# Routing of the first seven batches placed among the steps of the attention stage, the last batch beside the weights' load

**Trace summary.** The page is one execution under the profiler, slowest core; times in us unless marked ns, Lnnn a source line. Parts: engine busy times, 40 slices in busy tenths (PEclk is TensorE's granted clock), DMA queues, the critical chain, the costliest instruction groups (busy, mean ns, idle before and its releaser), DMA issues.

```text
span 3411.7 us, 40891 instructions
## 1 busy us (share of the span) xinstructions
PE 2837.5 (83%) x13846; PEld 1715.1 (50%) x13846; DVE 2211.3 (65%) x3983; ACT 1540.7 (45%) x2263; POOL 1217.6 (36%) x705
## 2 busy tenths in 40 slices
PE   7768878887764699999853999967898896999999
PEld 3344544454452355555542666634444443666666
DVE  0698888889894666676453222225777775777776
ACT  2667667666661244454410111127777873111111
POOL 0899999999992111111014111001111100001000
PEclk9888888899866899999965999988999998999999
DMA  3011111111111745556260000010000002000000
GB/s 106 35 34 35 38 38 34 36 37 37 35 38 40 103 69 85 91 79 88 26 197 15 24 22 25 19 52 7 13 7 7 7 1 56 7 7 13 7 7 13
DMA packets 103068, 135.68 MB, mean 40 GB/s; under 512 B 13809, under 2 KB 76145, under 8 KB 101713
## 3 DMA queue, kind: packets, MB, share of 16 engines
q1 hardware_dynamic: 97504, 124.24, 16.5%
q0 software_dynamic: 5360, 8.82, 0.9%
HBM read 107.12 MB, written 25.91 MB: 39 GB/s over the span
## 4 chain that ended last, share of the span: by engine, by line
PE 59%; DVE 12%; issue 11%; ACT 8%; POOL 7%; DMA 2%; SPq 1%; DVEq 0%; ACTq 0%; POOLq 0%
PE PS L1348 7%; PE PS L2121 7%; PE PS L2139 6%; POOL Z L699 4%; PE PS L1368 4%; DVE Z L649 3%; PE PS L1709 3%; POOL Z L710 2%; PE PS L962 2%; PE PS L437 2%; PE PS L469 2%; PE PS L1758 2%; PE PS L919 2%; ACT Z L1862 2%; PE PS L889 2%
## 5 line engine op out<-in xcount | busy, mean ns | idle before, releaser
L699 POOL TENSOR_TENSOR Z<-Z 128x1024 f32<-128x1024 f32 x256 | 600.9, 2373 | 15.4 <-PE PS L469 15.3
L649 DVE TENSOR_TENSOR_SCAN Z<-PS,Z 128x1024 f32<-128x1024 f32 x256 | 583.1, 2279 | 14.8 <-ACT PS L581 14.8
L469 PE MATMUL PS<-Z 128*128 128x128 f32 x2048 | 328.6, 309 | 154.0 <-DVE Z L662 133.7
L469 PEld LDWEIGHTS PS<-Z 128*128 128x128 f32 x2048 | 267.8, 160 | 306.3 <-DVE Z L649 143.4
L581 ACT ACTIVATE PS<-Z 128x511 f32<-128x511 f32 x512 | 331.7, 682 | 89.3 <-DVE Z L649 88.6
L1053 ACT ACTIVATE Z<-PS 128x512 f32<-128x512 f32 x320 | 189.7, 597 | 264.0 <-PE PS L944 263.4
L710 POOL TENSOR_TENSOR Z<-Z 128x1024 f32<-128x1024 f32 x120 | 284.5, 2370 | 15.6 <-ACT Z L596 15.5
L2121 PE MATMUL PS<-Z 128*128 128x512 f32 x576 | 274.0, 601 | 17.7 <-DVE Z L2254 17.7
L437 PE MATMUL PS<-Z 128*128 128x512 f32 x512 | 255.4, 616 | 35.6 <-ACT Z L516 34.8
L2172 ACT ACTIVATE Z<-PS 128x512 f32<-128x512 f32 x144 | 85.9, 596 | 417.4 <-PE PS L2121 417.4
L1144 DVE TENSOR_REDUCE Z<-PS 128x1 f32<-128x512 f32 (+2 forms) x384 | 183.3, 507 | 129.9 <-PE PS L920 126.0
(11 more groups left out here) (270 smaller groups left out, 5005.0 us busy)
## 6 DMA issues: line engine op xcount, KB each, us to landing
Z<-rows_b SPq DMA_DIRECT2D x128, 256.0 KB, 3.1
Z<-scr SPq DMA_DIRECT2D x256, 128.0 KB, 7.1
scr<-Z SPq DMA_DIRECT2D x32, 384.0 KB, 2.9
Z<-in_L_ffn_expert_wv SPq DMA_DIRECT2D x4, 2048.0 KB, 16.7
rows_y<-Z SPq DMA_DIRECT2D x35, 128.0 KB, 1.7
Z<-in_L_attn_x SPq DMA_DIRECT2D x8, 512.0 KB, 9.0
Z<-in_L_ffn_expert_proj SPq DMA_DIRECT2D x4, 1024.0 KB, 14.3
rows_n<-Z SPq DMA_DIRECT2D x8, 512.0 KB, 14.3
```

The lines of the kernel that those rows point to most:

```text
L469: ins = e.transpose(o[:, c * 128:(c + 1) * 128], self.h(k, c // 2)[:, c % 2, i * 128:(i + 1) * 128], ident)
L649: e.tensor_tensor_scan(h, a, h, 0.0, ALU.mult, ALU.add).then_inc(s["scan"], 1)
L699: e.tensor_tensor(self.h(k, f), self.du[b % 2][:, 2 * f:2 * f + 2, :], b3(self.Bs[k % 2], 1, [128, 2, 512]), ALU.mult).then_inc(s["hin"], 1)
```

**Timings so far.**

| what | value |
| --- | --- |
| median of 3 runs | 3399.04 us (3398.07 to 3402.15) |
| the profiled execution | 3413.61 us |
| its span | 3411.7 us, mean granted clock of TensorE 0.912 |
| busy: TensorE, VectorE, ScalarE, GpSimd | 2837.5, 2211.3, 1540.7, 1217.6 us |

**Task.**

```python
def _L0_ffn_ref(x, ln1_w, ln1_b, ln2_w, ln2_b, conv_w, attn_w, proj_w, router_w, expert_wv, expert_proj):
    n_head = 16
    x = x + _attn(x, ln1_w, ln1_b, conv_w, attn_w, proj_w, n_head)
    x = x + _moe(x, ln2_w, ln2_b, router_w, expert_wv, expert_proj)
    return x

def _moe(x, ln_w, ln_b, router_w, expert_wv, expert_proj):   # C = 256, E = 4, Dff = 1024
    h = _layernorm(x, ln_w, ln_b)
    logits = h @ router_w
    expert_idx = jnp.argmax(logits, axis=-1)
    E = router_w.shape[-1]
    out = jnp.zeros_like(x)
    for e in range(E):
        gv = h @ expert_wv[e]
        gate_raw, value = jnp.split(gv, 2, axis=-1)
        y = gate_raw * jax.nn.sigmoid(gate_raw) * value @ expert_proj[e]
        out = out + jnp.where((expert_idx == e)[..., None], y, 0.0)
    return out
```

**Modification.** A new class `Route` holds what one batch needs to be routed, as 14 pieces, `AT` giving the step of the attention at which each piece stands. For the first seven batches the pieces are put into stage B's list of steps, two groups of heads after the batch's own have ended; their normalized rows lie in `yf`, the transposed ones in `hp`, both buffers of the attention, with waits where they are used again. The transposes, the logits and the counts take their places in the ring of two PSUM banks. The normalizing and the copies of the transposes are done by ScalarE, where VectorE did them. In the list, `back` and `backed` stand one step later. The setup (router weights, constants, zeroed lists) stands at the start of stage B. Stage C routes the last batch alone, with the loads of `expert_wv` issued ahead of its rows' store, and those of `expert_proj` once its list places are there; the counts of a batch take 6 products in place of 14.

```diff
...
+class Route:
...
+    NE, REG = 4, 33 * 128
+    AT = (0, 1, 2, 3, 5, 6, 8, 10, 17, 18, 20, 22, 24, 26)
+    PIECES = len(AT)
+    def __init__(self, m, ar, stage):
+        self.m, self.b, NE = m, stage, self.NE
...
+        self.rt = ar.take([4, 4])
+        self.zero = ar.take([132]).bitcast(I32)
+        self.sb, self.nb = take_stats(ar), ar.take([4])
...
+    def sp(self, e):
+        m, d, s = self.m, self.m.d, self.s
+        e.dma_start(self.wr, d["L0_ffn_router_w"].rearrange("(k p) m -> p k m", p=128)).then_inc(s["d_r"], 16)
+        e.dma_start(self.upf, d["upper"]).then_inc(s["d_r"], 16)
+        e.dma_start(self.tab, d["tab"]).then_inc(s["d_r"], 16)
+        e.wait_ge(s["zero"], 1)
+        e.dma_start(self.lists.rearrange("(p n) o -> p (n o)", p=128), self.zero).then_inc(s["d_l"], 16)
+    def sp_steps(self, e):
+        s = self.s
+        def route(b, p):
+            if p == 4:
+                e.wait_ge(s["nt"], b + 1)
+                e.dma_start(self.rows_n[512 * b:512 * (b + 1)].rearrange("(i p) c -> p i c", p=128),
+                            self.nt[b]).then_inc(s["d_rows"], 16)
+        return route
+    def pe_steps(self, e):
+        m, s, ring, uses, prod = self.m, self.s, self.b.ring, self.b.uses, self.s["prod"]
+        def bank(*step):
+            r = uses[step]
+            e.wait_ge(*ring.done(r - 2))
+            return ring.buf(r)
+        def route(b, p):
+            if p == 4:
+                e.wait_ge(s["nt"], b + 1)
+                for kb in range(2):
+                    o = bank("route", b, 4, kb)
+                    for i in range(4):
+                        ins = e.transpose(o[:, i * 128:(i + 1) * 128], self.nt[b][:, i, kb * 128:(kb + 1) * 128], m.ident)
+                    ins.then_inc(prod, 1)
+            elif p == 6:
+                for kb in range(2):
+                    e.wait_ge(*ring.done(uses["route", b, 4, kb]))
+                e.wait_ge(s["d_r"], 48)
+                o = bank("route", b, 6)
+                for i in range(4):
+                    for k in range(2):
+                        ins = e.matmul(o[:, 4 * i:4 * i + 4], self.h2[b][:, k, i * 128:(i + 1) * 128], self.wr[:, k, :],
+                                       start=k == 0, stop=k == 1)
+                ins.then_inc(prod, 1)
+            elif p == 8:
+                o = bank("route", b, 8)
+                e.wait_ge(s["ob"], b + 1)
+                oh = self.ohb[:, 4 * b:4 * b + 4, :].rearrange(FLAT)
+                e.matmul(o[:, 0:16], self.upper, oh, start=True, stop=False)
+                e.matmul(o[:, 16:20], self.onesb, oh[:, 12:16], start=False, stop=False)
+                e.matmul(o[:, 4:16], self.onesb, oh[:, 0:12], start=False, stop=False)
+                for i in range(2, 5):
+                    ins = e.matmul(o[:, 4 * i:20], self.onesb, oh[:, 0:20 - 4 * i], start=False, stop=i == 4)
+                ins.then_inc(prod, 1)
+        return route
+    def act_steps(self, e):
+        m, s, ring, uses, vec = self.m, self.s, self.b.ring, self.b.uses, self.m.vec
+        def route(b, p):
+            s6, mv, r = self.sb
+            if p == 1:
+                e.wait_ge(s["moments"], b + 1)
+                act_rstd(e, m, m.own["act"], self.sb).then_inc(s["rstd"], 1)
+            elif p == 3:
+                e.wait_ge(s["nb"], b + 1)
+                if b < NB - 1:
+                    e.wait_ge(self.b.s["pj"], 2 * (b + 1))
+                for i in range(4):
+                    ins = e.activation(self.nt[b][:, i, :], m.R2[:, 4 * b + i, :], ACT.Identity, bias=self.nb[:, i:i + 1],
+                                       scale=r[:, i:i + 1])
+                ins.then_inc(s["nt"], 1)
+            elif p == 5:
+                if b < NB - 1:
+                    e.wait_ge(self.b.s["hc"], min(b + 4, NB) + 1)
+                for kb in range(2):
+                    u = uses["route", b, 4, kb]
+                    e.wait_ge(*self.b.made["route", b, 4, kb])
+                    e.activation(self.h2[b][:, kb, :], ring.buf(u), ACT.Identity, bias=vec["ln2b"][:, kb:kb + 1],
+                                 scale=vec["ln2w"][:, kb:kb + 1]).then_inc(*ring.over(u))
+        return route
+    def dve(self, e):
+        s, own = self.s, self.m.own["dve"]
+        e.memset(self.zero, 0).then_inc(s["zero"], 1)
+        e.wait_ge(s["d_r"], 48)
+        e.tensor_copy(self.upper, self.upf)
+        e.memset(self.onesb, 1.0)
+        e.memset(self.run, 0.0).then_inc(*own.tick())
+        self.run_set = own.now()
+        e.tensor_copy(self.ids, self.tab[:, 76:108]).then_inc(s["ready"], 1)
+    def dve_steps(self, e):
+        m, s, own, ring, uses = self.m, self.s, self.m.own["dve"], self.b.ring, self.b.uses
+        lg, gt, eq, a, ebase = self.lg, self.gt, self.eq, self.rt, self.tab[:, 67:75]
+        def route(b, p):
+            o, shape = self.oh[:, 4 * b:4 * b + 4, :], [128, 4, 4, 4]
+            row, col = lg.unsqueeze(2).to_broadcast(shape), lg.unsqueeze(3).to_broadcast(shape)
+            if p == 0:
+                if b < NB - 1:
+                    e.wait_ge(self.b.s["end"], self.b.end_use["project", b, 1] + 1)
+                if b:
+                    e.wait_ge(s["nt"], b)
+                dve_stats(e, own, lambda i: m.R2[:, 4 * b + i, :], self.sb).then_inc(s["moments"], 1)
+            elif p == 2:
+                s6, mv, r = self.sb
+                e.wait_ge(s["rstd"], b + 1)
+                e.scalar_tensor_tensor(self.nb, mv[:, :, 0], -1.0, r, ALU.mult, ALU.mult).then_inc(s["nb"], 1)
+            elif p == 7:
+                u = uses["route", b, 6]
+                e.wait_ge(*self.b.made["route", b, 6])
+                e.tensor_copy(lg.rearrange(FLAT), ring.buf(u)[:, 0:16]).then_inc(*ring.over(u))
+                e.wait_ge(*ring.done(u))
+                e.tensor_tensor(eq, row, col, ALU.is_equal).then_inc(*own.tick())
+                equal = own.now()
+                e.tensor_tensor(gt, row, col, ALU.is_gt)
+                e.wait_ge(*equal)
+                e.tensor_tensor(eq, eq, m.tri[:, 0:4, 0:4].unsqueeze(1).to_broadcast(shape), ALU.mult).then_inc(*own.tick())
+                e.wait_ge(*own.now())
+                e.tensor_tensor(gt, gt, eq, ALU.add).then_inc(*own.tick())
+                e.wait_ge(*own.now())
+                e.tensor_reduce(o.rearrange(FLAT), gt.rearrange("p a b c -> p (a b) c"), AX.X, ALU.add).then_inc(*own.tick())
+                e.wait_ge(*own.now())
+                e.tensor_scalar(o.rearrange(FLAT), o.rearrange(FLAT), 1.0, None, ALU.is_lt).then_inc(*own.tick())
+                e.wait_ge(*own.now())
+                e.tensor_copy(self.ohb[:, 4 * b:4 * b + 4, :], o).then_inc(s["ob"], 1)
+            elif p == 9:
+                u = uses["route", b, 8]
+                bk = ring.buf(u)
+                e.wait_ge(*self.b.made["route", b, 8])
+                e.wait_ge(*self.run_set)
+                e.tensor_tensor(a, bk[:, 0:16].rearrange("p (i e) -> p i e", e=4), b3(self.run, 1, [128, 4, 4]),
+                                ALU.add).then_inc(*own.tick())
+                e.wait_ge(*own.now())
+                e.tensor_tensor(a, a, b3(ebase[:, 0:4], 1, [128, 4, 4]), ALU.add).then_inc(*own.tick())
+                based = own.now()
+                e.tensor_tensor(self.run, self.run, bk[:, 16:20], ALU.add).then_inc(*ring.over(u))
+                self.run_set = ring.done(u)
+                e.wait_ge(*based)
+                e.tensor_tensor(a, a, o, ALU.mult).then_inc(*own.tick())
+                e.wait_ge(*own.now())
+                e.tensor_reduce(self.pos[:, 4 * b:4 * b + 4], a, AX.X, ALU.add).then_inc(*own.tick())
+                e.wait_ge(*own.now())
+                e.tensor_copy(self.posi[:, 4 * b:4 * b + 4], self.pos[:, 4 * b:4 * b + 4]).then_inc(s["posi"], 1)
+        return route
+    def pool_steps(self, e):
+        m, s = self.m, self.s
+        def route(b, p):
+            if p < 10:
+                return
+            if p == 10:
+                e.wait_ge(s["posi"], b + 1)
+                if b == 0:
+                    e.wait_ge(s["ready"], 1)
+                    e.wait_ge(s["d_l"], 16)
+            c = 4 * b + p - 10
+            e.indirect_dma_start(self.lists, bass.IndirectOffsetOnAxis(ap=self.posi[:, c:c + 1], axis=0),
+                                 self.ids[:, c:c + 1], None).then_inc(m.d_lists, 16)
+        return route
...
-    USES = 12
     LAG = 3
     QUADS = 4 * NB
...
             "sc", "max", "rows", "mhi", "mrest", "mmid", "mlow", "st", "exp", "pv", "yq", "yb", "ys", "yt", "yf", "pj",
             "end")}
         self.steps = self.order()
+        self.uses = {}
+        for step in self.steps + [("route", NB - 1, p) for p in range(Route.PIECES)]:
+            if step[0] in ("heads", "swap", "values") or step[0] == "route" and step[2] in (6, 8):
+                self.uses[step] = len(self.uses)
+            elif step[0] == "flip" or step[0] == "route" and step[2] == 4:
+                for kb in range(2):
```

(154 more changed lines are left out.)

146 lines of the change are left out of this document (33 added, 113 removed).

**Estimate beforehand.** The prediction took TensorE to bound the attention (busy 190.8 of 200 us), followed by a 127.7 us stretch in which it mostly waits. From 3399 us it took off 80 and added 38, giving 3357 us, range 3334 to 3384.

**Outcome.** New time over old: 0.984, so faster.

The changed kernel takes 3353.18 us (3346.61 to 3359.76, 4 runs) against 3400.6 us of the kernel before on the same chip: a ratio of 0.984, 95% interval 0.9813 to 0.9867. The two profiled executions took 3359.76 and 3413.61 us, with spans of 3358.0 and 3411.7 us.

A forecast was written before the change was run, and what follows sets the result against it.

The forecast's parts named there:

- 80 gained: Last residual add to first expert product: 45 us in place of 127.7, 83 less, with 3 kept back.
- 38 paid: Attention: 25 us of TensorE work, 12 of new stalls, 3 of set-up, less 2 from the later back-transpose.
- the landing of the scatters: Behind the attention: the wait for the last batch's four scatters to land, put at 9.96 us, as before the change.
- The remaining stretch: Last residual add to first expert product, with only the last batch routed there: 45 us, plus 3 kept back.
- transfers that collide: Between attention and first expert product: 3 us kept back from the 83 us gain.
- the chain of the last batch to its list places: Behind the attention: statistics, normalizing, transposes and copies, router, ranks, counts, places and estimates, 17 us together.
- VectorE's sum: Beside the scatters: GpSimd's piece of 9.30 us was put down to this residual sum; 2 us of it were left.
- TensorE's work: Attention: router, transposes and counts of seven batches added to a full TensorE, 25 us at full clock.
- 12 of stalls: Attention: new stalls from VectorE's chain of small dependent operations, 225 ns each, in front of its maxima, 12 us.
- moving the back-transpose one step later: Attention: the later step gives 2 us back.
- The new set-up: At the start of the attention stage: adds 3 us.
- The way in which it could have ended slower: Ring banks and VectorE's chains stall TensorE 12 us or more in each of seven batches: 3428 us; chance of slower 0.05.

**Why the prediction was right, and which of its terms missed.**

**The cause.** The kernel got faster because the routing of seven of eight batches left a stretch of 127.7 us in which TensorE mostly waited (it was busy for 43.1), and the attention, into which it went, grew by 21.0 us only. The stretch from the last residual add to the first expert product fell to 50.75 us (-76.9), and the attention rose from 600.3 to 621.3 us. With +0.9 ahead of the first score and +1.4 behind the stretch, that is the 53.7 us between the two profiled spans; the medians differ by 47.4 (3400.6 to 3353.18). In three more traces of the changed attention it took 623.9 to 627.6 us, and 599.2 in a second one of the attention before, so its price is 21 to 28 us. The forecast was 3357 us, with 80 gained and 38 paid.

Of the 76.9 us, 66.7 are the way from the last residual add to the last list places (81.4 before, 14.6 after). Another 20.8 lie between those places and the end of the last scatter's instruction (25.8 before, 5.0 after): GpSimd was still issuing the 16 scatters of four batches there, one of them beside VectorE's residual sum, and has four to issue now. Against this, the landing of the scatters takes 8.3 us more, and the way from the first fetch to the first product 2.3 more.

**That it was the routing and not the order of the transfers was shown.** The change also moved the 8 MB of expert_wv ahead of one store alone, and 4 MB of expert_proj behind the list places. With all eight batches still routed behind the attention and only the transfers reordered, the stretch was 125.6 us and the time 3406.22 us against 3405.54, a ratio of 0.9999 (0.9976 to 1.0021). The chain of waits of the kernel before had named 11.3 us for a store and 6.3 us behind it; without them the last list places came 2.9 us earlier and the stretch was 2.1 us shorter. A wait on a chain is worth what is left when the next path takes over.

**The remaining stretch was forecast as 48 us (45, and 3 for transfers that collide) and is 50.8.** By parts: the chain of the last batch to its list places was put at 17 us and took 14.6 (1749.26 to 1763.88). Four scatters were put at 5 and took 5.0, from 1763.88 to 1768.90. From the first fetch to the first product it was 10.6 before and is 12.8. The landing of the scatters was put at 10 us, 2 more were left for VectorE's sum, and 3 for collisions; it took 18.3 (1768.90 to 1787.19), and that is the term that was mis-sized. The sum costs nothing here: moved behind the products of the experts, it left a wait of 19.5 us. In the kernel before it had stood beside a scatter, whose instruction then took 9.30 us where the others took 0.96; after the change the scatters are issued before it starts. The Trainium skill, page "SBUF — State Buffer", Terms, says that VectorE and GpSimd share a pair of ports which one holds for a whole instruction; the 9.30 us beside a sum of 8.68 us agree.

**Why the landing is 18.3 us and not 10 is settled in part.** In the kernel before, 10.0 us passed after the last scatter with the DMA engines idle. After the change 8 MB of weights run until about 1770 us at over 400 GB/s, with the store of the last rows and the 4 MB of expert_proj behind. Four traces with these transfers unchanged show the wait at 16.5, 18.3, 19.5 and 19.9 us. With the store of the last rows issued between the second and the third load of expert_wv (it landed in 9.9 us, where it took 31.8) the wait was 16.6 us, which is within that spread, so the store alone does not explain it. With the loads of expert_proj held back until the scatters had landed it was 15.3, 1.2 us below the shortest of the four, on one execution. Neither comes to 10. The Trainium skill, page "DMA: Bandwidth & Descriptors", section "Queues, rings and completion order", says that each DMA engine takes the queues in turn, and that a completion count is raised only when every earlier write of that engine is done, across its queues. By that rule, the scatters' count waits for writes of the weights and rows issued ahead of it. With expert_proj held back the store of the rows, issued 15 us before the last scatter ended, landed in the same moment as the scatters (1786.73), which agrees. No run took all transfers away, so what makes up the 8 us over the idle case stays open. The same page, "Anatomy of one DMA", puts the fixed cost of one transfer at about 2 us; the last scatters of the kernel before, with the DMA engines idle, took a median of 8.6 us from issue to landing, over four times that, and the measurement decides.

**The price in the attention was forecast as 38 us and is 21 to 28, and two terms of it were mis-sized.** With the routing of the first seven batches left out (so that the output lacks the experts' part for them), the stage took 593.3 us in one trace, so the routing costs 28.0 us against the profiled execution and 31 to 34 against the three others. The medians differ by 20.8 us (3353.18 and 3332.37), and by 27 if each is taken as a ratio to the kernel before (0.984 and 0.9761). TensorE's work was put at 25: the router's products take 13.1, the transposes 7.6, and the counts 0.3 us a batch by their rows, 23 together. That leaves 5 to 11 us where 12 of stalls were priced, so this term was too large by 1 to 7. VectorE had 60 us of 200 idle; that its chains of small operations mostly fell into that fits, but was not tried apart. What can be named of the stalls is the ring of two PSUM banks, which the routing now shares: in front of a head's product TensorE waits 7.2 us for ScalarE's copies of the transposes, where it waited 0.0 before. The cost is also uneven: in the profiled execution, up to the last score, the first six batches cost 22.3 us (570.2 against 547.9 without the routing), 3.7 each, while the seventh, behind the last score, costs 5.7 (51.1 against 45.4) and up to 10 where the granted clock there was 0.88.

Without the routing the stage was not as long as before, but 7.0 us shorter (593.3 against 600.3), where 2 were forecast from moving the back-transpose one step later: that is the second mis-sized term. With that one step put back, the part from the first score to the last took 575.4 us, against 568.7 to 572.3 with it: 3 to 7 us. Over the whole attention TensorE had stood in front of these transposes for ScalarE's copy for 6.7 us, and stands there for 0.7 us now (7.7 with the step put back). The new set-up was put at 3 us; the first score came 0.9 us later, but between executions it moves by 15 us (1115.8 to 1131.5), so no cost of the set-up was shown. So the stage paid 28.0 - 7.0 = 21.0 us in the profiled execution.

**What fell on the forecast's side and what didn't.** Against 80 gained stand 76.9 us, and against 38 paid 21 to 28: both are smaller, the second by more, which is why the time came out a little below 3357 us. That it came as near as 4 us is in part luck, as a landing of the scatters that took 18.3 us and not 10 was set off by smaller stalls and a larger gain from the moved back-transpose. The way in which it could have ended slower, 12 us of stalls in each of the seven batches, is refuted by the 28 to 34 us of work and stalls for all of them.

**What to carry to other kernels.**

Serial work in a stretch where the busiest engine stands still can be worth moving even into a stage that this engine bounds, if it is latency and not work: here moving seven batches took 77 us off one side and put 28 to 34 us on the other. Price the added side by the work of the bounding engine in rows at full clock, 23 us here, and leave less for the chains of the other engines as long as those have idle time: here 5 to 11 us for all seven batches. Look at the end of the stage apart, where the last piece of added work may find less to hide behind: the seventh batch cost 6 to 10 us there, the others 3.7 each. Before crediting a wait on a chain, ask what the next longest path is; and when one engine waits for a copy in every round, moving the waiting step one place later may give more than it looks: here 3 to 7 us of 600 with a change of one line.

**What the runs showed of the hardware.**

From the end of the last scatter into DRAM (128 numbers, issued by GpSimd) to the next fetch 10.0 us passed with idle DMA engines, and 15.3 to 19.9 us with weights or rows in flight. In the idle case the scatters and the fetches that GpSimd issued differ in how long they take to land (count, median us from issue to landing):

```profile
lists<-Z POOLq DMA_INDIRECT x8, 8.6
Z<-lists,Z POOLq DMA_INDIRECT x4, 2.7
```

While the scatters were in flight the DMA engines moved far less than their rate before and after, though they count as busy. The windows of the execution with VectorE's sum moved behind the experts' products (us, busy times, granted clock, DMA share, GB/s):

```profile
1755.00:1760.00 5.00, 0.00 (x0) 0.00 (x0) 4.34 (x24) 0.00 (x0) 3.81 (x4) 0.50 1.01 418
1760.00:1765.00 5.00, 0.00 (x0) 0.00 (x0) 2.25 (x12) 0.00 (x0) 0.04 (x1) 0.50 1.60 179
1765.00:1770.00 5.00, 0.00 (x0) 0.00 (x0) 0.00 (x0) 0.00 (x0) 0.00 (x0) 0.50 1.14 92
1770.00:1775.00 5.00, 0.00 (x0) 0.00 (x0) 0.00 (x0) 0.00 (x0) 0.00 (x0) 0.50 0.76 91
...
1780.00:1785.00 5.00, 0.00 (x0) 0.00 (x0) 0.00 (x0) 0.00 (x0) 3.31 (x4) 0.50 1.01 338
```

418 GB/s, then 179, then 92 and 91 for ten microseconds, then 338. The store of the rows alone is not what holds the rate down between. With the store issued between the second and the third load of expert_wv it had landed at 1757.1 us, and the rate still fell, with the loads of expert_proj in flight (same columns):

```profile
1757.00:1762.00 5.00, 0.00 (x0) 0.00 (x0) 4.41 (x24) 0.00 (x0) 3.83 (x4) 0.50 1.00 420
1762.00:1767.00 5.00, 0.00 (x0) 0.00 (x0) 4.72 (x12) 0.00 (x0) 0.00 (x0) 0.50 1.21 136
1767.00:1772.00 5.00, 0.00 (x0) 0.00 (x0) 5.00 (x1) 0.00 (x0) 0.00 (x0) 0.50 1.04 130
1772.00:1777.00 5.00, 0.00 (x0) 0.00 (x0) 0.96 (x1) 0.00 (x0) 0.00 (x0) 0.50 0.83 96
```

The same loads of expert_proj, held back until the scatters had landed, ran at 334 GB/s (1792 to 1797 us of that execution). So the rate was low where scatters were in flight, with the store or without it. How the scatters would bring that about was not shown.
